# Scatter of expert rows by choice and node, and no combine stage, in a two-layer graph kernel

### What is the reference?

```python
logits = xt @ Wr + br                                  # 3125 nodes, 8 experts
top_p, top_idx = jax.lax.top_k(softmax(logits), 2)
weights = top_p / top_p.sum(axis=-1, keepdims=True)
xn = (xt - mu) * jax.lax.rsqrt(var + LN_EPS)
xe = xn[None, :, :] * ln_g[:, None, :] + ln_b[:, None, :]
h = gelu(einsum('end,edh->enh', xe, W1) + b1)          # D = 256, H = 1024
y = einsum('enh,ehd->end', h, W2) + b2[:, None, :]
out = (weights[:, :, None] * y[top_idx]).sum(axis=1)   # the two chosen experts of each node
x = x + out
# layer 1 begins: layer norm of x, then x @ W_src and x @ W_dst
```

### What does the change do?

The table of expert rows in DRAM gets a row for each (choice, node) pair and one more for padding slots. The dispatch plan also works out each slot's row in it. The expert stage stores its rows there by an indirect DMA that GpSimd issues, after VectorE has added the expert's bias. The combine stage is gone. The projection of layer 1 loads the table five tiles at a time, for each choice, and VectorE adds the weighted rows to x ahead of the layer norm.

```diff
             act.wait_ge(made, 6)
-            act.dma_start(S.y_dram[SLOTS:SLOT_ROWS, :], zero[:, :]).then_inc(zs, 16)
+            for m in range(2):
+                act.dma_start(S.y_dram[m * NODES_PAD + NODES:(m + 1) * NODES_PAD, :], zero[0:NODES_PAD - NODES, :]
+                              ).then_inc(zs, 16)
             act.dma_start(S.key_dram[0:1].rearrange("(a b) -> a b", a=1), edge[0:1, 0:1]).then_inc(ends_out, 16)
...
                    allow_small_or_imprecise_dtypes=True).then_inc(made, 1)
-            g.iota(node_no[:, :], [[P, NODE_TILES]], base=0, channel_multiplier=1,
+            g.iota(node_no[:, :, :], [[NODES_PAD, 2], [P, NODE_TILES]], base=1, channel_multiplier=1,
                    allow_small_or_imprecise_dtypes=True).then_inc(made, 1)
...
                     ins = v.tensor_scalar(hot_tile[:, j, m, :], step[:, :], part[:, 1, m, bass.ds(t, 1)],
-                                          node_no[:, bass.ds(t, 1)], ALU.is_equal, ALU.mult)
+                                          node_no[:, m, bass.ds(t, 1)], ALU.is_equal, ALU.mult)
                 ins.then_inc(ph["places"], 1)
             after(dve, ph["listed"], NODE_TILES)
-            own(v.tensor_copy(S.slot_node[:, :], S.ps[:, 2, 0:SLOT_TILES]))
+            own(v.tensor_copy(code[:, :], S.ps[:, 2, 0:SLOT_TILES]))
+            own.wait()
+            own(v.tensor_scalar(flag[:, 0, :], code[:, :], float(NODES_PAD + 1), -float(NODES_PAD), ALU.is_ge, ALU.mult))
+            own(v.tensor_scalar(flag[:, 1, :], code[:, :], 0.0, float(2 * NODES_PAD + 1), ALU.is_equal, ALU.mult))
+            own.wait()
+            own(v.scalar_tensor_tensor(flag[:, 0, :], code[:, :], -1.0, flag[:, 0, :], ALU.add, ALU.add))
+            own(v.scalar_tensor_tensor(S.slot_row[:, :], code[:, :], -1.0, flag[:, 1, :], ALU.add, ALU.add))
+            own.wait()
+            own(v.tensor_scalar_max(S.slot_node[:, :], flag[:, 0, :], 0.0))
             own.wait()
...
     with Phase(nc, "experts") as ph:
-        ph.for_gathers("x_in0", "x_in1")
+        ph.for_gathers("x_in0", "x_in1", "y_out0", "y_out1")
         xs = ph.sb("slot_rows", [P, 2, D])
         idx = ph.sb("node_idx", [P, 2], I32)
+        rowi = ph.sb("row_idx", [P, 2], I32)
+        b2 = ph.sb("expert_b2_rows", [P, E0, D])
         small = ph.sb("g_b_b1", [P, 2, 4 + HC])
...
                              ).then_inc(ph[f"small_in{h}"], 16)
+            for e in range(E0):
+                sp.dma_start(b2[:, e, :], A["eb2"][e:e + 1, :].rearrange("a d -> (a d)").partition_broadcast(P)
+                             ).then_inc(ph["b2_in"], 16)
             pairs(sp, load)
...
                                              ).then_inc(ph[f"x_in{h}"], 16)
-            pairs(pool, gather)
+
+            def scatter(i, h, t, n, again=True):
+                if again or h:
+                    pool.wait_ge(ph[f"y_out{1 - h}"], (i + h) * 16)
+                nc.gpsimd.tensor_copy(rowi[:, h:h + 1], S.slot_row[:, bass.ds(t, 1)]).then_inc(ph["row_ready"], 1)
+                pool.wait_ge(ph["row_ready"], n)
+                pool.wait_ge(ph["y_ready"], n + 2)
+                pool.sem_inc(ph["scatter_gate"], 1)
+                nc.gpsimd.indirect_dma_start(S.y_dram, bass.IndirectOffsetOnAxis(ap=rowi[:, h:h + 1], axis=0),
+                                             ys[:, h, :], None).then_inc(ph[f"y_out{h}"], 16)
+
+            gather(0, 0, 0, 1)
+            gather(0, 1, 1, 2)
+            for h in range(2):
+                gather(1, h, h + 2, h + 3)
+                scatter(0, h, h, h + 1, again=False)
+            with pool.Fori(1, SLOT_TILES // 2 - 1) as i:
+                for h in range(2):
+                    gather(i + 1, h, i * 2 + (h + 2), i * 2 + (h + 3))
+                    scatter(i, h, i * 2 + h, i * 2 + (h + 1))
+            for h in range(2):
+                scatter(SLOT_TILES // 2 - 1, h, SLOT_TILES - 2 + h, SLOT_TILES - 1 + h)
+            for h in range(2):
+                pool.wait_ge(ph[f"y_out{h}"], 16 * (SLOT_TILES // 2))
 
...
 
-            def y(h, i, n):
+            def y(h, i, n, again=True):
+                e = dve.value_load(S.expertI[0:1, bass.ds(i * 2 + h, 1)], min_val=0, max_val=E0 - 1)
                 dve.wait_ge(ph["y_psum"], n + 2)
-                dve.wait_ge(ph[f"y_out{h}"], i * 16 + 16)
-                nc.vector.tensor_copy(ys[:, h, :], S.ps[:, 1, 0:D]).then_inc(ph["y_ready"], 1)
+                if again:
+                    dve.wait_ge(ph[f"y_out{h}"], i * 16)
+                nc.vector.tensor_tensor(ys[:, h, :], S.ps[:, 1, 0:D], b2[:, bass.ds(e, 1), :].squeeze(1), ALU.add
+                                        ).then_inc(ph["y_ready"], 1)
 
             xe(0, 0, 1)
             xe(1, 0, 2)
-            with dve.Fori(0, SLOT_TILES // 2 - 1) as i:
+            dve.wait_ge(ph["b2_in"], 16 * E0)
+            for h in range(2):
+                xe(h, 1, h + 3)
+                y(h, 0, h + 1, again=False)
+            with dve.Fori(1, SLOT_TILES // 2 - 1) as i:
                 xe(0, i + 1, i * 2 + 3)
...
             act.sem_inc(ph["hidden"], 2 * 2)
-            for h in range(2):
-                act.sem_inc(ph[f"y_out{h}"], 16)
 
...
 
-            def out(i, h, t, n):
-
-                act.wait_ge(ph["y_ready"], n + 2)
-                act.dma_start(S.y_dram[bass.ds(t * P, P), :], ys[:, h, :]).then_inc(ph[f"y_out{h}"], 16)
-
-
             gelu(0, 0, 0, 1)
             with act.Fori(0, SLOT_TILES // 2 - 1) as i:
                 gelu(i, 1, None, i * 2 + 2)
-                out(i, 0, i * 2, i * 2 + 1)
                 gelu(i, 0, None, i * 2 + 3)
-                out(i, 1, i * 2 + 1, i * 2 + 2)
             last = SLOT_TILES // 2 - 1
             gelu(last, 1, None, last * 2 + 2)
-            out(last, 0, last * 2, last * 2 + 1)
-            out(last, 1, last * 2 + 1, last * 2 + 2)
-            for h in range(2):
-                act.wait_ge(ph[f"y_out{h}"], 16 * (SLOT_TILES // 2) + 16)
 
...
-def combine(nc, S, A):
...
-            def gather(i, t, j, n):
-                after(pool, ph["w_staged"], n)
-                pool.sem_inc(ph["gather_gate"], 1)
-                for m in range(2):
-                    nc.gpsimd.indirect_dma_start(yr[:, j, m, :], None, S.y_dram,
-                                                 bass.IndirectOffsetOnAxis(ap=idx[:, j, m:m + 1], axis=0)
-                                                 ).then_inc(ph[f"y_in{j}"], 16)
-
-            pool.sem_inc(ph["w_staged"], RING)
-            skewed(pool, stage, gather)
...
-            for i, t, j, n in tiles(dve):
-                x = S.X[:, bass.ds(t, 1), :].squeeze(1)
-                after(dve, ph["b_psum"], n)
-                v.tensor_tensor(x, S.ps[:, j % 2, 0:D], x, ALU.add).then_inc(ph["b_added"], 1)
-                dve.wait_ge(ph[f"y_in{j}"], i * 32 + 32)
-                after(dve, ph["b_added"], n)
-                v.scalar_tensor_tensor(x, yr[:, j, 0, :], S.w1[:, bass.ds(t, 1)], x, ALU.mult, ALU.add
-                                       ).then_inc(ph["y1_added"], 1)
-                after(dve, ph["y1_added"], n)
-                v.scalar_tensor_tensor(x, yr[:, j, 1, :], S.w2[:, bass.ds(t, 1)], x, ALU.mult, ALU.add
-                                       ).then_inc(ph["x_done"], 1)
...
         el = ph.sb("el_rows", [P, 2, RING, D + 2])
+        yr = ph.sb("y_of_choices", [P, 3, 2, RING, D])
         xT = S.QF[:, :, :].rearrange("p t (c n) -> p t c n", c=2)
         block = ph.block()
         fives = [range(k * RING, (k + 1) * RING) for k in range(T5)]
 
+        def choice_in(sp, k, m):
+            first = m * NODES_PAD + k * RING * P
+            sp.dma_start(yr[:, k % 3, m, :, :], S.y_dram[first:first + RING * P, :].rearrange("(t p) d -> p t d", p=P)
+                         ).then_inc(ph[f"choice{m}_in{k % 3}"], 16)
+
         @block.sync
         def _(sp):
+            for k in range(3):
+                choice_in(sp, k, 0)
             sp.dma_start(S.attn[:, :], bcast(A["attn"])).then_inc(ph["weights_in"], 16)
             sp.dma_start(S.Ws[:, :, 0:D], A["Ws"].rearrange("(c p) n -> p c n", p=P)).then_inc(ph["weights_in"], 16)
             sp.dma_start(S.Wd[:, :, :], A["Wd"].rearrange("(c p) n -> p c n", p=P)).then_inc(ph["weights_in"], 16)
             sp.dma_start(rows[:, 0:D], bcast(A["bs"])).then_inc(ph["weights_in"], 16)
             sp.dma_start(S.bd[:, :], bcast(A["bd"])).then_inc(ph["weights_in"], 16)
+            for k in range(3, T5):
+                sp.wait_ge(ph["blended"], k - 2)
+                choice_in(sp, k, 0)
             for k in range(T5):
...
                 a, z = fives[k][0], fives[k][-1] + 1
+                for m, w in enumerate((S.w1, S.w2)):
+                    dve.wait_ge(ph[f"choice{m}_in{k % 3}"], 16 * (k // 3 + 1))
+                    for t in fives[k]:
+                        own(v.scalar_tensor_tensor(S.X[:, t, :], yr[:, k % 3, m, t % RING, :], w[:, t:t + 1],
```

(19 more changed lines are left out.)

### What did one profiled run look like?

One profiled execution on the slowest core, in us unless ns is written; L12 is line 12 of the kernel. 1 busy time (PEld: TensorE's weight loads), 2 busy tenths in 40 slices (PEclk: granted clock), 3 DMA queues, 4 the chain that ended last, 5 costly groups with the idle time before them and its releaser, 6 DMA issues. The chain is left out here.

```text
span 2681.6 us, 45343 instructions
## 1 busy us (share of the span) xinstructions
PE 1873.5 (70%) x9998; PEld 1485.6 (55%) x9999; DVE 1320.7 (49%) x4254; ACT 907.7 (34%) x2376; POOL 1336.9 (50%) x2163
## 2 busy tenths in 40 slices
PE   3575337754999559999995546555566469956996
PEld 2343225544777449999982434434444347746885
DVE  5322242256777651111114537777777677783232
ACT  2232111112997313333320122222222259932442
POOL 1777777762887001111108037777777658831000
PEclk7786555555999759999995776566766679976997
DMA  5888878753887155555543127888888758830001
GB/s 163 251 236 227 230 216 245 221 153 110 272 275 235 35 195 182 188 180 177 183 136 91 66 74 218 228 226 230 229 228 235 196 168 277 276 101 22 1 0 48
DMA packets 356309, 470.95 MB, mean 176 GB/s; under 512 B 37209, under 2 KB 311120, under 8 KB 356236
## 3 DMA queue, kind: packets, MB, share of 16 engines
q1 hardware_dynamic: 191448, 227.70, 27.5%
q0 software_dynamic: 45408, 124.48, 18.4%
q10 hardware_dynamic: 119380, 117.86, 12.9%
HBM read 338.99 MB, written 130.95 MB: 175 GB/s over the span
## 5 line engine op out<-in xcount | busy, mean ns | idle before, releaser
L519 POOL DMA_INDIRECT score_mix_el_of_sources<-el_table,score_mix_gather_idx x420 | 410.2, 977 | 117.5 <-issue 115.2
L519 POOL DMA_INDIRECT score_mix_xn_of_sources<-h_table,score_mix_gather_idx x420 | 407.5, 970 | 117.2 <-issue 113.9
L1090 PE MATMUL ps<-aggregate_step_rows,ggregate_weighted_onehot 128*128 128x257 f32 x1680 | 394.4, 392 | 38.5 <-DVEq L1068 30.1
L2053 PE MATMUL ps<-er_parts,score_mix_dst_onehot_T 128*128 x1260 | 275.3, 380 | 164.4 <-DVE score_mix_dots L1965 148.0
L1090 PEld LDWEIGHTS ps<-aggregate_step_rows,ggregate_weighted_onehot 128*128 128x128 f32 x1680 | 308.5, 191 | 124.1 <-DVE edge_sums L1075 53.8
L1075 DVE TENSOR_TENSOR edge_sums<-ps,edge_sums 128x257 f32 x504 | 211.6, 420 | 107.0 <-PE ps L1090 106.8
L1035 POOL TENSOR_SCALAR ggregate_weighted_onehot<-iota_row,aggregate_rel_and_weight 128x128 f32<-128x128 f32 x336 | 263.9, 795 | 0.0
L2053 PEld LDWEIGHTS ps<-er_parts,score_mix_dst_onehot_T 128*128 128x128 bf16 x1260 | 133.4, 122 | 225.3 <-issue 181.5
L1889 ACT ACTIVATE ps<-ps 128x1280 f32<-128x1280 f32 x84 | 102.6, 1222 | 416.9 <-DVE ps L1956 416.9
L1527 ACT ACTIVATE experts_hidden_T<-ps,experts_g_b_b 128x128 f32<-128x128 f32 x448 | 127.9, 369 | 270.4 <-PE ps L1570 270.4
L1050 ACT ACTIVATE ggregate_weighted_onehot<-aggregate_distance,aggregate_rel_and_weight 128x128 f32<-128x128 f32 x504 | 212.2, 483 | 5.6
(11 more groups left out here) (414 smaller groups left out, 3168.7 us busy)
## 6 DMA issues: line engine op xcount, KB each, us to landing
aggregate_step_rows<-rows_by_step SPq DMA_DIRECT2D x168, 640.0 KB, 5.6
experts_expert_w<-in_eW SPq DMA_DIRECT2D x56, 1024.0 KB, 5.0
rows_by_step<-score_mix_xn_of_sources ACTq DMA_DIRECT2D x84, 640.0 KB, 4.4
rows_by_step<-score_mix_el_of_sources ACTq DMA_DIRECT2D x84, 640.0 KB, 4.4
score_mix_rel_bcast<-rel_by_step_rows SPq DMA_DIRECT2D x168, 160.0 KB, 4.4
expert_w<-in_eW SPq DMA_DIRECT2D x8, 1024.0 KB, 11.9
y_by_slot<-experts_y_rows ACTq DMA_DIRECT2D x56, 128.0 KB, 1.7
score_mix_xn_of_sources<-h_table,score_mix_gather_idx POOLq DMA_INDIRECT x420
```

Source lines behind the costliest of these rows:

```text
L519: nc.gpsimd.indirect_dma_start(got[:, h, j, :], None, table, bass.IndirectOffsetOnAxis(ap=idx[:, h, j:j + 1], axis=0)).then_inc(ph[f"gathe ...
L1090: nc.tensor.matmul(S.ps[:, j, 0:D + 1], hotw[:, h, j, :], rowsB[:, h, j, :], start=True, stop=True).then_inc(ph["sums_psum"], 1)
L2053: mm(z(half)[:, j * D:(j + 1) * D], hot_j, S.er3[:, bass.ds(b, 1), m, :].squeeze(1), start=m == 0, stop=m == 2)
```

### What were the times without the change?

| | us |
|---|---|
| time, median of 3 runs (2680.3 to 2682.07) | 2681.35 |
| the profiled execution's own time | 2683.38 |
| its span | 2681.6 |
| expert stage, in the trace from about 992 to 1405 | 413 |
| combine stage, about 1405 to 1481 | 76 |
| projection of layer 1, about 1481 to 1545 | 64 |

### What happened to the run time?

Run time went up by 15.9%.

| | before | after |
|---|---|---|
| time, median, us | 2681.57 (4 runs, 2680.3 to 2682.07) | 3107.61 (4 runs, 3106.27 to 3110.97) |
| span of the profiled execution, us | 2681.6 | 3104.5 |
| mean granted clock of TensorE | 0.768 | 0.751 |

The changed kernel is slower: ratio 1.1591, 95% interval 1.1575 to 1.1607. It takes 426 us more, where 82 were forecast.

The account below looks back on a forecast made before the run. The prediction took TensorE as the limit of the expert stage, busy 395.17 of 397 us. Its terms summed as 2681 - 76 + 127 + 6 + 25 = 2763 us, 8 times in 10 between 2705 and 2835.

Parts of the forecast that it names:

- The combine stage gone, -76: Behind the expert stage: the combine stage takes 76 us and goes away entirely, -76 us.
- +6 for the bias loads and the last scatter: Expert stage: eight bias loads in front of the first weights, and the last scatter, add about +6 us.
- A new wait of TensorE for each tile's gather: Expert stage: transposes wait for a gather held behind a scatter, some 2.3 us for nearly each of 56 tiles, about +127.
- The landing: Expert stage: the delayed gather needs at least 2.7 us to land, so transposes start at T+5.3 to T+6.3.
- The clock: Expert stage: idle time may lower TensorE's clock, as in stages at 0.52 or 0.77; on top of the sum, unsized.
- The start of the late gather: Expert stage, GpSimd: after scatter and index copy the gather starts about 2.5 to 3.1 us after the down-projection ends.
- +14 for the blends: Projection: VectorE gets 50 blends of 485 ns, 24 us, partly hidden under loads and waits for TensorE; about +14 us.
- +11 for the loads: Projection: weights queue behind six 640 KB loads taking 14 to 22 us, some 7 covered; about +11 us.
- The way to the other side: Expert stage: GpSimd's steps take less than they seem, wait under 0.5 us a tile, about 2650 us; chance of faster 0.09.

### Why was the prediction wrong in size and right in direction?

The main cause of the measured outcome is the order in GpSimd's program. It issues gather and scatter in turn; a scatter waits for its tile's finished rows, and the gather behind it is the one that TensorE wants next. Two things then added to that wait: a slow landing beside the weight load, and a low clock behind the idle time. With nothing but the gathers moved ahead of the scatters the kernel took 2650.71 us instead of 3107.61, and the expert stage took 395.5 us from first to last finished rows, as before the change (395.3). With the scatters taken out, and only their waits and their length kept, the kernel took 3103.19 us.

- **The combine stage gone, -76, and +6 for the bias loads and the last scatter.** Off by 10 us: -60.2 where -70 was forecast. From the last finished rows to the projection's first load the time fell from 79.6 to 15.2 us, -64.4. The first finished rows came 4.2 us later; with the bias loads issued ahead of it, the first weight load starts at 989.40 instead of 986.56. The end of the stage was sized too small: 13.0 us pass between the last scatter's instruction (it ends at 1868.49) and the projection's first load (1881.50). With the scatters taken out, the last rows and that load are 8.5 us apart instead of 15.2. What fills those 8.5 was not tested.
- **A new wait of TensorE for each tile's gather, 2.3 us a tile, +127.** This is the step that failed. The wait came, and by the mechanism forecast, but the term was mis-sized: the stage took 8.33 us more a tile, +458.2. The forecast's own steps add up to transposes 5.2 to 5.8 us behind the start of the rows' copy, not the 5.3 to 6.3 it states; the measured figure is 8.91. Two things were left out of the term.
  - *The landing.* The forecast let a gather land in the least time seen, 2.7 us, where the median before was 4.2, and did not ask what else would be moving then. The delayed gather starts at 1207.14, and the 1 MB weight load, released by the end of the up-projection, at 1207.43: the two now go together, and the gather lands in 5.5 us. That makes the idle time 5.4 us a tile. With the weight load cut to 64 KB the gathers landed in 2.8 us, and the idle time for them fell from 293.5 to 157.3 us.
  - *The clock.* The forecast named it as a thing that could come on top, outside the sum. It came in nearly every tile: behind the idle time the transposes took 0.69 us instead of 0.38 and the down-projection 5.92 us instead of 3.62, and the mean clock of the stage fell from 1.00 (2.4 GHz) to 0.78, a mix of that level and 1.2 GHz. With products whose results nobody reads in most of the wait, the clock stayed at 1.00, both were 126 us shorter, and the kernel took 3002.61 us in spite of the added work. The Trainium skill tells of this pattern in another kernel (TensorE: Matmul & The Clock Gate, HAM oscillation — how this bites in real kernels): it waits for a DMA in every tile and starts each tile's products at the low clock. The trace agrees: the median transpose takes 422 ns here, against 273 before the change.
- **The start of the late gather, 2.5 to 3.1 us behind the end of the down-projection.** Near: it starts 1207.14 - 1203.91 = 3.23 us behind the start of the rows' addition, with 0.82 us from those rows to the scatter, 1.00 for the scatter, 0.20 for the index copy and 0.79 to the gather.
- **The projection, +14 for the blends and +11 for the loads.** Right within 3 us. The first use of the weights moved from 5.8 us (1489.27 - 1483.49) to 16.4 us (1897.88 - 1881.50) behind the stage's first load, +10.6; the rest of the stage grew from 55.2 to 72.3 us, +17.1.
- **The way to the other side, about 2650 us if the gathers came in time.** That is the time of the kernel with the gathers moved ahead, 2650.71 us. But the reason given, that GpSimd's steps might be shorter than they seem, was not it; the gathers came in time by their place in the program.

The forecast was 344 us short, and 331 of them lie in the expert stage. The contention with the weight load, which it did not mention, and the clock, which it named but did not price, were some 136 + 126 = 262 us, each measured in a run of its own. The wait would have been 286 - 136 = 150 us even without the contention, 23 more than the 127 forecast, and 20 are idle time ahead of the down-projection. Another 8 are slower products that the added ones did not give back (134 - 126), and the last 18 or so in the stage have no cause shown.

### What carries over to other kernels?

When a store moves onto the engine that also issues the prefetches, look at what each instruction waits for in program order: a store waits for the end of a tile's work, a prefetch must not stand behind it. Put the prefetch as many tiles ahead as the store lags. And when a wait on the limiting engine is forecast, price it fully: take the landing time at the moment where the transfer will now start, with what is issued there, and the clock behind the wait from rows of a stage that already idles.

### What was not expected of the hardware?

- The gather of 128 rows lands, at the median, in 2.8 us where the 1 MB weight load issued beside it is cut to 64 KB, and in 5.5 us where it is whole. It was 4.2 us in the kernel before, where the tile looked at had it issued 1.2 us behind the weight load.
- An idle stretch of TensorE cost more than its own length, by the clock behind it: with idle stretches of 5.4 us and of 2.8 us a tile the down-projection's products took 320.8 and 321.2 us, at a mean clock of 0.78 and 0.80 over the stage, against 202.8 us at 1.00 without them. Added products whose results nobody reads, 274.1 us of them, made the kernel 105 us faster.
